# Order of placements and place of the near and lower sums at the end of a deform layer

## The edit

The row placements are issued ahead of the above ones, and ahead of three waits that guard the above banks, where before they took turns with them. `most` is made for half 0 alone, by GpSimd. For half 1, TensorE adds `near` and `lower` to the total one after the other. VectorE makes no `most`. The sums of `most`, `near`, `lower`, and then of `side`, are issued for both halves of the pixels ahead of the `upper` ones.

```diff
@@ gpsimd @@
             TT(near[u][:, :], straight[u][:, :], pixel[u][:, :], ALU.add).then_inc(s["near_ready"], 1)
+        pool.wait_ge(s["near_ready"], 1)
+        pool.wait_ge(s["lower_ready"], 1)
+        TT(most[:, :], near[0][:, :], lower[0][:, :], ALU.add).then_inc(s["most_ready"], 1)
@@ vector @@
-        def join(u):
-            dve.wait_ge(s["near_ready"], u + 1)
-            dve.wait_ge(s["lower_ready"], u + 1)
-            TT(most[u][:, :], near[u][:, :], lower[u][:, :], ALU.add).then_inc(s["most_ready"], 1)
...
         lower_products(1)
-        join(0)
-        join(1)
         side_products(1, 1)
@@ tensor @@
-        def add_up(products, i, start=False, stop=False):
-            for u in range(NCH):
-                for h in range(2):
+        def add_up(product, u, i, start=False, stop=False):
+            for h in range(2):
...
+        for k in range(4):
+            place("row", 0, 3 + k)
+            last = place("row", 1, 4 + k)
+        last.then_inc(s["row_done"], 1)
+        place("row", 0, 7).then_inc(s["row_done"], 1)
         pe.wait_ge(s["rows_ready"], 1)
         pe.wait_ge(s["cross_ready"], 1)
         pe.wait_ge(s["cols_ready"], 2)
-        for k in range(4):
-            place("row", 0, 3 + k)
-            last = place("row", 1, 4 + k)
-            if k == 3:
-                last.then_inc(s["row_done"], 1)
+        for k in range(5):
             for u in range(NCH):
-                place("above", u, k)
-        place("row", 0, 7).then_inc(s["row_done"], 1)
-        for u in range(NCH):
-            place("above", u, 4).then_inc(s["above_done"], 1)
+                last = place("above", u, k)
+                if k == 4:
+                    last.then_inc(s["above_done"], 1)
...
-        pe.wait_ge(s["most_ready"], 2)
+        pe.wait_ge(s["most_ready"], 1)
+        pe.wait_ge(s["near_ready"], 2)
+        pe.wait_ge(s["lower_ready"], 2)
         for i in range(len(HALVES)):
-            add_up(most, i, start=True)
-            pe.wait_ge(s["side_ready"], 4)
-            add_up(side, i)
+            add_up(most, 0, i, start=True)
+            add_up(near[1], 1, i, start=True)
+            add_up(lower[1], 1, i)
+        pe.wait_ge(s["side_ready"], 4)
+        for i in range(len(HALVES)):
+            for u in range(NCH):
+                add_up(side[u], u, i)
+        for i in range(len(HALVES)):
             pe.wait_ge(s["upper_ready"], 2 * (i + 1))
-            add_up(upper, i, stop=True).then_inc(s["summed"], 1)
+            for u in range(NCH):
+                last = add_up(upper[u], u, i, stop=True)
+            last.then_inc(s["summed"], 1)
```

More of the change, by code:

```diff
@@ L1345, in deform_layer @@
     cols, rows_, cross, down, up = ([mem.sb(f"part_{n}{u}", [P, CH]) for u in range(NCH)] for n in ("cols", "rows", "cross", "down", "up"))
-    pixel, column, straight, near, lower, most, upper, side = (
-        [mem.sb(f"{n}{u}", [P, CH]) for u in range(NCH)] for n in ("pixel", "column", "straight", "near", "lower", "most", "upper", "side"))
+    pixel, column, straight, near, lower, upper, side = (
+        [mem.sb(f"{n}{u}", [P, CH]) for u in range(NCH)] for n in ("pixel", "column", "straight", "near", "lower", "upper", "side"))
+    most = mem.sb("most", [P, CH])
     y, scaled = mem.sb("y3", [P, CH]), mem.sb("scaled3", [P, CH])
@@ L1621, in spread @@
             return last
-        def add_up(products, i, start=False, stop=False):
-            for u in range(NCH):
-                for h in range(2):
[L1627 to L1630, removed]
+        def add_up(product, u, i, start=False, stop=False):
+            for h in range(2):
+                at = (2 * h + TURN[u]) % NQ * C
+                to = C * (2 * u + h)
+                last = nc.tensor.matmul(banks[TOTAL[i]][to:to + C, HALVES[i]], fold[at:at + 2 * C, :], product[at:at + 2 * C, HALVES[i]],
+                                        start=start, stop=stop)
             return last
```

## The program it belongs to

```python
def _deform_sample(xn, py, px):
    ...
    def corner(yi, xi, wgt):
        ...
        return v * (wgt * valid)[None]
    return corner(y0, x0, (1 - fy) * (1 - fx)) + corner(y0, x0 + 1, (1 - fy) * fx) \
         + corner(y0 + 1, x0, fy * (1 - fx)) + corner(y0 + 1, x0 + 1, fy * fx)
```

## Baseline

| | |
|---|---|
| time before, median of 3 runs | 140.45 us (139.28 to 141.88) |
| the profiled execution's own time | 139.5 us |
| its span, slowest core (all cores) | 137.8 us (136.0 to 137.8) |
| TensorE busy | 123.1 us, 89% |
| VectorE busy | 97.0 us, 70% |
| ScalarE busy | 73.4 us, 53% |
| GpSimd busy | 40.6 us, 29% |
| the chain that ended last: share of TensorE, VectorE, ScalarE | 70%, 12%, 8% |
| the chain from 122.37 to 127.91 us | placements, L1613 |
| the chain from 127.91 to 130.88 us | sums, L1629 |
| statistics of one half, L1497 | 0.43 us |
| granted TensorE clock from 112.0 to 127.9 us | 1.00 |

### One profiled run, no edit

The page is one execution under the profiler, slowest core; times in us unless marked ns, Lnnn a source line. Parts: engine busy times, 40 slices in busy tenths (PEclk is TensorE's granted clock), DMA queues, the critical chain, the costliest instruction groups (busy, mean ns, idle before and its releaser), DMA issues.

```text
span 137.8 us, 6149 instructions; the slowest of 8 cores (136.0 to 137.8 us)
## 1 busy us (share of the span) xinstructions
PE 123.1 (89%) x2733; PEld 84.8 (62%) x2733; DVE 97.0 (70%) x229; ACT 73.4 (53%) x160; POOL 40.6 (29%) x52
## 2 busy tenths in 40 slices
PE   5788999899889997999999998988999999999910
PEld 5774668667667945533578565666687677676300
DVE  7477999989537795796696656855776682747862
ACT  4067888977947465622461475557006604498130
POOL 7547898766454000590000000000000000652000
PEclk9999999999999999999999999999999999999995
DMA  3899700000000000000000000000000210505002
GB/s 123 187 275 199 240 4 5 0 5 10 5 5 5 0 0 5 5 0 0 5 0 0 0 5 5 7 5 5 5 0 0 54 32 5 38 8 43 2 0 76
DMA packets 3786, 4.70 MB, mean 34 GB/s; under 512 B 1520, under 2 KB 2736, under 8 KB 3760
## 3 DMA queue, kind: packets, MB, share of 16 engines
q1 hardware_dynamic: 3760, 4.31, 14.2%
HBM read 3.52 MB, written 0.26 MB: 27 GB/s over the span
## 4 chain that ended last, share of the span: by engine, by line
PE 70%; DVE 12%; ACT 8%; issue 4%; DMA 3%; DVEq 0%; SPq 0%; ACTq 0%
PE pair L1613 14%; PE pair L1021 10%; PE pair L711 5%; PE pair L180 5%; PE pair L701 5%; PE pair L1250 4%; PE pair L1228 4%; DMA xw<-in_xw 3%; PE pair L730 3%; PE pair L1219 2%; ACT X L597 2%; PE pair L669 2%; PE pair L1629 2%; PE pair L1281 2%; PE pair L1056 2%
## 5 line engine op out<-in xcount | busy, mean ns | idle before, releaser
L1386 POOL TENSOR_TENSOR straight<-column,part_cols 128x512 f32<-128x512 f32 x2 | 2.6, 1288 | 57.3 <-DVE column L1448 55.9
L423 POOL TENSOR_TENSOR X<-X,mx 128x1024 f32<-128x1024 f32 (+1 forms) x10 | 15.7, 1577 | 5.3 <-DVE mx L500 5.3
L1021 PE MATMUL pair<-xs,w1s 96*32 96x256 f32 (+1 forms) x216 | 15.9, 451 | 0.4 <-ACT xs L982 0.4
L1182 ACT ACTIVATE z<-pair,bias 128x138 f32<-128x138 f32 x32 | 9.4, 377 | 7.0 <-PE pair L1228 7.0
L180 PE MATMUL pair<-ident 128*128 128x128 f32 x98 | 12.7, 281 | 0.2 <-DVE x L516 0.2
L1021 PEld LDWEIGHTS pair<-xs,w1s 96*32 96x32 f32 x216 | 6.8, 110 | 9.5 <-issue 5.4
L180 PEld LDWEIGHTS pair<-ident 128*128 128x128 f32 x98 | 11.5, 192 | 1.2 <-issue 0.8
L1613 PE MATMUL pair<-held_yd,w 32*32 32x512 f32 x128 | 11.6, 601 | 0.0
L496 DVE TENSOR_TENSOR X<-pair,table 128x1024 f32<-128x1024 f32 (+1 forms) x10 | 10.0, 1005 | 1.2 <-PE pair L701 1.1
L1613 PE MATMUL pair<-held_xyd,w 32*32 32x512 f32 x160 | 10.6, 602 | 0.0
L620 ACT ACTIVATE PT<-pair 128x512 f32<-128x512 f32 x16 | 8.8, 595 | 3.3 <-PE pair L711 3.2
(11 more groups left out here) (195 smaller groups left out, 287.3 us busy)
## 6 DMA issues: line engine op xcount, KB each, us to landing
w3p<-in_w3p SPq DMA_DIRECT2D x1, 544.0 KB, 6.1
w3m<-in_w3m SPq DMA_DIRECT2D x1, 544.0 KB, 6.5
xw<-in_xw SPq DMA_DIRECT2D x2, 256.0 KB, 3.9
x<-in_x SPq DMA_DIRECT2D x1, 512.0 KB, 6.3
masks<-in_masks SPq DMA_DIRECT2D x1, 384.0 KB, 5.1
own<-x SPq DMA_DIRECT2D x8, 32.0 KB, 2.1
own_mask<-head_sig SPq DMA_DIRECT2D x8, 32.0 KB, 3.2
out<-y SPq DMA_DIRECT2D x2, 128.0 KB, 2.1
```

The costliest lines, as they stand in the source:

```text
L423: nc.gpsimd.tensor_tensor(groups(X[j % DEEP], w), groups(X[j % DEEP], w), spread_out(mx[j % DEEP], w), ALU.subtract)\
L1021: last = nc.tensor.matmul(acc[half][g][C * b:C * b + C, columns], wts[:, 3 * g + row, :], xs[:, b, rows.start + row:rows.stop + row, :].re ...
L1182: nc.scalar.activation(dst, src, ACT.Prelu, bias=bias, alpha=SLOPE).then_inc(s["z_ready"], 1)
```

## On the chip

The edit cost 2.3% of the run time.

The changed kernel takes 143.43 us (median, 142.73 to 145.74) where the one before took 140.26 us in the same comparison; the ratio is 1.0233, with a 95% interval of 1.0146 to 1.0319. It is slower by about 3.3 us; the interval leaves between 2.0 and 4.5 us, so the loss is clear, but whether it is over 2% is not. The ratio leaves out the slow executions, 141.88 us before and 145.74 us after.

A forecast was written before the change was run, and what follows sets the result against it. TensorE's placements were taken to set the end: 2.3 us later above placements plus 1.1 us for longer sums made 3.4, less a little overlap 3.2 us. Predicted 143.6 us, range 142.0 to 144.8.

The forecast's parts named there:

- 2.3 us for the placements: TensorE's row and above placements: with rows first, the above ones end some 2.3 us later.
- 1.1 us for the sums behind them: TensorE's sums after the placements: second mask multiply near 4.15 us after the first set instead of 3.07, adding 1.1 us.
- the 0.2 us that the forecast took off its sum of 3.4 for overlap: Whole kernel: the sum of 3.4 us, less a little for what may overlap, gives 3.2 us.
- nine rounds, 7.8 us: TensorE's placements: five row and five above, one round overlapping; at least 7.6 us, likelier 7.8, against about 5.3 before.
- 0.2 us for the earlier start: Start of TensorE's row placements: dropping the wait ahead of the rows returns about 0.2 us.
- 4.3 had been forecast: Above placements of both halves on one tile set: ten turns instead of five, upper products 4.3 us later, near 13.2.
- the guess that the rows and the above placements overlap by one round: TensorE's placements: five for row tiles and five for above tiles, one round overlapping, so nine rounds.
- The pass of 0.42 us: TensorE placements issued as a lone pair: two passes of 0.42 us hold the tiles for 0.84 us at least.
- eight sets of 0.43 us in a row: TensorE's sums on the second half's tiles: near and lower twice, side twice, upper twice, at 0.43 us a set.
- 3.2 us to the first total and two steps of 0.43 on VectorE: Behind the first set: 7 x 0.43 + 0.2 = 3.2 us, then mask multiply (0.43) and a statistics step of like length.
- What was said to be worth nothing: Sums taken off VectorE and side products made early: the freed engine waits for the above placements all the same.
- twelve rounds, 2.6 us more than changed: Row placements one half after the other: twelve 0.86 us rounds instead of nine, upper products at 11.5 us.

## Looking back

### Why the prediction was right

The forecast was 143.6 us, and 143.43 us was measured, 3.2 us over the kernel before. Its two terms, 2.3 us for the placements and 1.1 us for the sums behind them, came in at their size. Times below are counted from the start of ScalarE's second `part_cols`, where the kernels can be laid over each other (the common count), and are medians of the eight cores. On that count the second mask multiply, `y<-pair,own_mask`, comes 3.36 us later, so the 0.2 us that the forecast took off its sum of 3.4 for overlap did not show there; the time, 3.2 us by the medians, is not fine enough to part the two.

**The main cause: idle tiles of the PE array.** The kernel before issued two row and two above placements in turns, on four disjoint sets of four 32x32 tiles. With the rows ahead, mostly two sets at a time have work. A round is one placement on every set at work; the forecast put nine rounds, 7.8 us, in the place of five rounds of 1.06, and subtracted 0.2 us for the earlier start, 2.3 us in all. The first sums started at 6.48 us before and at 8.77 after: 2.29 us. With the turns alone put back, behind their three waits, VectorE's upper products started at 6.76 us again (changed 8.88, before 6.76), so the order of the placements is the whole of it. That it is the tiles is shown by moving the above placements of one half (one of the two fields) onto the tiles of the other, with the same matmuls, order and PSUM banks: upper products 3.99 us later still, where 4.3 had been forecast. And with the row placements of the two halves one after the other, so that four tiles instead of eight work, they started 2.03 us later. The Trainium skill says in TensorEngine Tiling (Array Packing), section Tiling Modes, under Key Properties, that tiles operate independently and that different tiles can load weights and multiply in parallel. The traces agree that they work in parallel: in 0.86 us, 42 to 49 matmul records are under way or begun with sixteen tiles at work, and 26 to 28 with eight. They do not do so at full rate: a round takes 1.06 us on sixteen tiles and about 0.86 on eight.

Nine rounds rested on the guess that the rows and the above placements overlap by one round. In the changed kernel's trace they overlap by two, but the second is mostly lost again. The first above matmul starts at 3.67 us and the last row matmul ends at 5.37, so both are under way for 1.70 us; from 3.67 to the first sums the five above rounds then take 5.10 us, where five times 0.86 is 4.3. Net of these 0.8 us the overlap saves 0.9 us, about the one round counted; that part of the term was right in size and not in its working. What the earlier start of the rows gave was not measured apart. The pass of 0.42 us was read where matmuls of earlier placements were still being started, at 117.52 us in the trace of the kernel before; on tiles without company a pass takes 0.43.

**The second cause: a longer row of sums behind the last placement.** A set of sums is what TensorE adds to one total for one product of one field. The forecast counted eight sets of 0.43 us in a row on the second field's tiles, and put the second mask multiply 4.15 us behind the first set of sums, where it had been 3.07, 1.1 us more. Measured were 12.92 - 8.77 = 4.15 us and 9.55 - 6.48 = 3.07. The terms that it wrote down, 3.2 us to the first total and two steps of 0.43 on VectorE, make 4.07 and not 4.15. Measured, the first multiply came 3.34 us behind the first set and the second 0.81 behind that, so the exact hit on 4.15 is in part luck. Two things make up the longer row. The separate sums of near and lower cost two sets: with both products joined by GpSimd the second multiply came 0.84 us earlier. Issuing all side sums ahead of the first upper ones holds the first total back, so that VectorE's multiply and statistics of the first 256 pixels stand in the way of the second multiply: with the sets issued in the old order, one half of the pixels after the other, it came 0.44 us earlier.

**How the two add up.** With all of the sums put back, and the placements left as changed, the kernel took 1.0118 times the time before (1.0061 to 1.0175); with only the turns put back, 1.0056 (1.0019 to 1.0094). On the common count the first leaves 2.14 us of the 3.36 and the second 1.07, and 0.15 belong to neither alone. With the sums of before, the pace behind the placements is set by VectorE's upper products. In the kernel before they start 0.27 us behind the first sums, as VectorE is still at the side products. With the rows ahead the side products are done early, and the upper ones start 0.11 us behind the first sums. That gives 0.16 us back, but only with the old sums. With the changed sums TensorE sets the pace, and the order of placements costs its whole 2.29 us.

**What was said to be worth nothing was so in the changed kernel.** VectorE has two joins fewer, and waits 2.60 us for the above placements all the same, as it does (2.61) when it makes the joins. Side products start 0.56 us earlier (4.86 instead of 5.42) and, with the changed sums, feed nothing that was waiting.

**What the forecast missed in an experiment.** For the row placements of the two halves one after the other it counted twelve rounds, 2.6 us more than changed, and 2.03 were measured. The step that failed is that sets overlap by one round where one chain follows another: the records point to about 1.7 us, two rounds, with both chains under way, and the seam that was added saved 1.6 rounds net.

### What to carry to other kernels

On an array split into tiles, count the disjoint tile sets that each stretch of the instruction order keeps at work: "busy" reads full with half of them idle. An order that finished one product 0.56 us sooner finished the next one 2.12 us later, and the next one was on the path. Moving an addition from VectorE, which had to wait anyway, onto TensorE as two more accumulating matmuls is not free where the same tiles must take them behind the last input; count the sets on the longest tile, and put those of the first output ahead of everything that only the second one needs. To compare traces of cores that arrive at different times, count from an instruction that the change leaves alone: here that turned a scatter of 2.4 us into one of 0.03.

### What the runs showed of the hardware

A placement that has its tiles to itself needs 0.86 us for its two passes (0.43 us from pass to pass, in the lines below), and with four sets of tiles at work a round takes 1.06 us (122.19 to 123.25 in the kernel before): sixteen tiles do four placements in the time of 1.23 alone, not of one.

A chain on free tiles starts before the one ahead of it in program order has ended. In the changed kernel's trace, core 0, the first above matmul is recorded at 124.20 us and the last row matmul, which was issued ahead of it, at 125.31 to 125.90: they overlap by 1.70 us. Of the 72 records of the nine row placements, 18 start behind that first above one. So on TensorE the order written is not the order in which matmuls on different tiles start, as recorded.

The four matmuls of one placement sit in four different row groups and write one PSUM bank, each to its own 32 partitions. The Trainium skill's page TensorEngine Tiling (Array Packing) says in Restrictions and Gotchas, Gotcha 1, that different row tiles cannot access the same PSUM bank simultaneously. The measurement differs for such disjoint partitions. With the row placements one set at a time, the four matmuls of a pass start within 0.04 us (0.63 us for the four, 0.59 for one), the next four 0.43 us later, and a placement still takes two passes and not eight. Timeline of TensorE in that kernel, core 0:

```profile
125.06 0.63 PE L1610 MATMUL pair<-held_yd,w 32*32 32x512 f32 x4
...
125.49 0.63 PE L1610 MATMUL pair<-held_yd,w 32*32 32x512 f32 x4
```
